# An attention and feed-forward layer on one core: every engine's loops written out as straight code

## The chip, the cores and the metric

The kernel runs on one core of one Trainium2 chip. The metric is the device time of one execution, in microseconds (us). The five engines of a core are called as in the profile: PE (matrix multiplies; PEld are its weight loads), DVE, ACT, POOL and SP. SP issues all transfers.

## The reference

The reference is one pre-norm transformer layer in float32 on x of 4 batches x 1024 rows x 256 columns:

```python
x = x + attn(layernorm(x))
x = x + ffn(layernorm(x))
```

`attn` has 16 heads of 128: q, k, v with biases, rotary turning of q and k, scores / sqrt(128), a causal mask that sets masked scores to 0, and a softmax by magnitude:

```python
max_v = jnp.max(jnp.abs(scores), axis=-1, keepdims=True)
sgn = jnp.sign(scores)
attn_w = sgn * jnp.exp(sgn * scores - max_v)
attn = attn_w / (jnp.sum(jnp.abs(attn_w), axis=-1, keepdims=True) + 1e-06)
```

Then come the values, the output projection and its bias. `ffn` is `down(silu(gate(x)) * up(x))` with a hidden width of 704 and integer weights that are brought to float by a zero point and a scale per row.

## The kernel before

Each float32 operand of a matmul is split into a high and a low part, and `product` (line 389) issues three matmuls for each product. PE transposes the tiles that a later matmul needs with their other side ahead (line 448).

The work is one long software pipeline, written by hand for each engine apart. Each engine has its own program in its own block function, and engines meet only at semaphores: `wait_ge(semaphore, value)` before an instruction, `.then_inc(semaphore, 1)` behind it. The values are counts since the start of the kernel, so each grows with the batch, the iteration and the slot.

One **slot** handles one tile: 128 query rows of one head, 8 tiles a head, 32 slots (`SLOTS`) for an **iteration** of 4 heads. Within a slot the stages of several tiles are interleaved: PE computes the scores of tile s+2 (`scores`), transposes the weights of tile s-1 (`transposes`), and on odd or even slots multiplies with the values (`weigh_values`) or with the output weights (`project_out`); in some slots it also projects q, k or v of the next head (`project_qk`, `project_v`). ACT takes signs, exponentials and sums; DVE the maxima (`maxima`, line 810), the low parts (line 729), the rotary products (`rotate_parts`, lines 774 and 775) and the accumulation (`accumulate`, line 831); POOL masks, multiplies and adds. SP swaps halves of q and k by DMA (`swap`, line 329) and loads weights.

A batch has 4 iterations. On each engine a batch is laid out in the same way: a head of the batch (first projections, 5 slots), then a loop of 3 iterations (`Fori(0, ITERS - 1)`, the inner loop), then the 4th iteration written out on its own because its end differs, then the feed-forward part, 12 units of gate, up and down products. Round that stands a loop of 4 batches (`Fori(0, BATCH)`, the outer loop). So the inner loop's branch goes back twice in each batch and falls through once, and the outer loop's goes back three times. The branch instructions stand on these lines: PE 557 (inner) and 538 (outer), DVE 947 and 911, ACT 688 and 676, POOL 1079 and 1058, SP 355 and 347.

Within the loops the counters b and g are registers, so a value such as `it * SLOTS + tile + 1` is no constant. The engine's own instruction stream computes it before the wait, with an instruction of register arithmetic (ALU_OP or FUSED_REGOPS in the trace; REGISTER_ALU or ISA in the lists of order below).

At the end of a batch DVE's last work is `output(1)` (lines 980 and 984), which scales and adds the last half of the feed-forward result; its first work of the next batch is `first_rotate_parts(0)` and `(1)` (lines 774 and 775) on the first two projections of PE, which wait in turn for the normalized input of the next batch (`norm_low`, line 729). Behind the rotary products stand SP's swap, then POOL's additions and PE's first scores of the batch.

Of the kernel before, what the change touches and what calls it, by code (L numbers as in the profile page):

```python
# [25 lines left out]
BATCH, SEQ, DM = 4, 1024, 256  # L26
# [6 lines left out]
ITERS = HEADS // ITER_HEADS  # L33
# [62 lines left out]
def pj_at(slot, last):  # L96

    if slot < 0 or slot % TILES not in PJ_SLOTS or (last and slot >= SLOTS - TILES):
        return None  # L100
    head, c = slot // TILES + 1, PJ_SLOTS.index(slot % TILES)
    return 4 * head + c, head, c
# [11 lines left out]
def build(nc, x, w_attn, biases, bo, rope_cos, rope_sin, w_gu, w_dn, s_gu, s_dn, ident, out):  # L114
    with ExitStack() as ctx:
# [134 lines left out]
        def w_split_at(slot):  # L250

            if slot < FIRST_SLOT:
                return None
            for chunk, at in enumerate(W_SPLIT_SLOTS):
                if slot >= at and (slot - at) % (2 * TILES) == 0:
                    return (slot - at) // (2 * TILES), chunk
            return None
# [29 lines left out]
        def take_waits(eng):  # L287

            eng.sem_inc(passed, 1)
# [4 lines left out]
        @block.sync  # L294
        def _(sp):
            def load_weights(n, m, chunk, ring):

                at, size = W_CHUNK * chunk, W_CHUNK
                sp.wait_ge(ws_lo, n + 1)
                src = w_attn[m:m + 1, :, at:at + size] if isinstance(m, int) else w_attn[bass.ds(m, 1), :, at:at + size]  # L300
                take_waits(sp)
                sp.dma_start(w_stage[:, ring, :], src.rearrange("a p n -> (a p) n")).then_inc(ws_in[ring], 16)

            def load_biases(m, ring):
                src = biases[m:m + 1, :, :] if isinstance(m, int) else biases[bass.ds(m, 1), :, :]
                sp.dma_start(bias_sb[:, ring, :], src.rearrange("a p n -> (a p) n")).then_inc(bias_in[ring], 16)

            sp.dma_start(xn, x[0, :, :].rearrange("(t p) d -> p t d", p=P)).then_inc(x_in, 16)
            sp.dma_start(id_sb[:, :], ident).then_inc(ident_in, 16)  # L310
            load_biases(0, 0)
            for chunk in range(WS_RING):
                load_weights(chunk, 0, chunk, chunk)
            for dst, src in ((cos_t[:, :], rope_cos), (sin_t[:, :], rope_sin), (bo_sb[:, :], bo),
                             (sdn_sb[:, :], s_dn), (sgu_sb[:, :, :], s_gu)):
                sp.dma_start(dst, src).then_inc(const_in, 16)
            load_biases(1, 1)
            for n in range(WS_RING, 2 * W_CHUNKS):
                load_weights(n, n // W_CHUNKS, n % W_CHUNKS, n % WS_RING)
            sp.sem_inc(y_out, 16)  # L320

            def swap(n, c):

                sp.wait_ge(qk_lo, n + 1 if c == SWP_RING else n - c + SWP_RING)
                take_waits(sp)
                sp.wait_ge(parts_done, n + 1)
                r, part = c % SWP_RING, PART_RING + c % PART_RING
                for h in range(2):
                    sp.dma_start(swp[64 * h:64 * h + 64, r, :], raw[64 - 64 * h:128 - 64 * h, part, :])\
                        .then_inc(swap_in[c], 16)  # L330

            def slot(s, it, g, last):
                pj = pj_at(s - 1, last)
                if pj:
                    swap(it * ITER_PJ + pj[0], pj[2])

                ws = w_split_at(s + 2)
                if ws and s + 2 <= LAST_SLOT:
                    k, chunk = ws
                    m = k if last else g * 2 + k + 2  # L340
                    if chunk == 0:
                        sp.wait_ge(parts_done, it * ITER_PJ + 4 * (2 * k + 2))
                        take_waits(sp)
                        load_biases(m, k % 2)
                    load_weights(it * ITER_WS + W_CHUNKS * (k + 2) + chunk, m, chunk, chunk % WS_RING)

            with sp.Fori(0, BATCH) as b:
                for c in range(4):
                    swap(b * BATCH_PJ + c, c)
                sp.wait_ge(y_out, b * (16 * 2) + 16)  # L350
                take_waits(sp)
                sp.dma_start(acc[:, :, :], x[bass.ds(b, 1), :, :].rearrange("a (t p) d -> p (a t) d", p=P)).then_inc(acc_in, 16)
                for s in range(FIRST_SLOT):
                    slot(s, b * ITERS, None, False)
                with sp.Fori(0, ITERS - 1) as g:
                    for s in range(FIRST_SLOT, FIRST_SLOT + SLOTS):
                        slot(s, b * ITERS + g, g, False)
                for s in range(FIRST_SLOT, LAST_SLOT + 1):
                    slot(s, b * ITERS + ITERS - 1, None, True)
                    if s == GU_LOAD_SLOT:  # L360

                        sp.wait_ge(qk_lo, b * BATCH_PJ + BATCH_PJ + SWP_RING)
                        for n in range(GU_CHUNKS):
                            sp.dma_start(fw_stage[n].bitcast(I32), fw[n][0]).then_inc(fw_in[n], 16)
                    if s == DN_LOAD_SLOT:
                        sp.wait_ge(fw_lo, b * len(fw) + GU_CHUNKS)
                        for n in range(GU_CHUNKS, len(fw)):
                            src = fw[n][0]
                            sp.dma_start(fw_stage[n][:, 0:src.shape[1]].bitcast(I32), src).then_inc(fw_in[n], 16)

                x_next = x[bass.ds((b + 1) % BATCH, 1), :, :]
                sp.wait_ge(lt_ready, b * (4 * KD) + 4 * KD)
                sp.dma_start(xn, x_next.rearrange("a (t p) d -> p (a t) d", p=P)).then_inc(x_in, 16)
                for c in range(2):
                    sp.wait_ge(y_done, b * 4 + 2 * c + 2 + Y_RING)
                    take_waits(sp)
                    sp.dma_start(out[bass.ds(b, 1), HALF * c:HALF * (c + 1), :].rearrange("a (t p) d -> p (a t) d", p=P),
                                 acc[:, 4 * c:4 * c + 4, :]).then_inc(y_out, 16)
            sp.wait_ge(y_out, 16 * 2 * BATCH + 16)
            sp.wait_ge(x_in, 16 * (BATCH + 1))  # L380
            sp.wait_ge(acc_in, 16 * BATCH)
# [3 lines left out]
        def _(pe):  # L385
# [149 lines left out]

            pe.wait_ge(ident_in, 16)
            norm_transposes(0, range(2 * KD), LN1_BANKS)
            with pe.Fori(0, BATCH) as b:
                pe.wait_ge(lt_lo, b * (4 * KD) + 2 * KD + TP_RING)
                pe.wait_ge(ws_lo, b * (ITERS * ITER_WS) + W_CHUNKS - 1 + WS_RING)  # L540

# [12 lines left out]
                bank_user[0] = (vraw_ready, b * BATCH_VP + 4)  # L554
                for s in range(FIRST_SLOT):
                    slot(s, b * ITERS, False)
                with pe.Fori(0, ITERS - 1) as g:
                    it = b * ITERS + g
                    bank_user[0] = (parts_done, it * ITER_PJ + pj_at(FIRST_SLOT - 1, False)[0] + 1)
                    for s in range(FIRST_SLOT, FIRST_SLOT + SLOTS):  # L560
                        slot(s, it, False)
# [25 lines left out]
        def _(act):  # L587
# [85 lines left out]
                norm_root(half, half)  # L673
            norm_high(0, range(2 * KD), LN1_BANKS)
            act.wait_ge(const_in, 16 * CONSTS)
            with act.Fori(0, BATCH) as b:
                for c in range(2):
                    v_high(b * BATCH_VP + c, 0, c)
                    qk_high(b * BATCH_PJ + c, c, 0)
# [5 lines left out]
                v_high(b * BATCH_VP + 3, 0, 3)  # L685
                for s in range(FIRST_SLOT):
                    slot(s, b * ITERS, False)
                with act.Fori(0, ITERS - 1) as g:
                    for s in range(FIRST_SLOT, FIRST_SLOT + SLOTS):
                        slot(s, b * ITERS + g, False)  # L690
                for s in range(FIRST_SLOT, LAST_SLOT + 1):
# [34 lines left out]
        def _(dve):  # L726
# [181 lines left out]
            for n in range(W_CHUNKS - 1, ITER_WS):  # L908
                first_weights(n)
            dve.wait_ge(const_in, 16 * CONSTS)  # L910
            with dve.Fori(0, BATCH) as b:
                def first_v_bias(unit):
                    v_bias(b * BATCH_VP + unit, 0, first_v_bank(unit))

# [29 lines left out]
                            nc.vector.tensor_tensor(acc[:, t, :], acc[:, t, :], bo_sb[:, :], ALU.add).then_inc(acc_init, 1)  # L944
                dve.wait_ge(acc_init, b * TILES + TILES)
                take_waits(dve)
                with dve.Fori(0, ITERS - 1) as g:
                    for s in range(FIRST_SLOT, FIRST_SLOT + SLOTS):
                        slot(s, b * ITERS + g, False)
                for s in range(FIRST_SLOT, LAST_SLOT + 1):  # L950
# [55 lines left out]
        def _(pool):  # L1006
# [48 lines left out]
                if not (last and s + 2 >= SLOTS):  # L1055
                    mask_signs(s + 2, it)

            with pool.Fori(0, BATCH) as b:
                def first_add(c):
                    rotate_add(b * HEADS + 1, c)  # L1060

# [14 lines left out]
                first_low(3)  # L1076
                for s in range(FIRST_SLOT):
                    slot(s, b * ITERS, False)
                with pool.Fori(0, ITERS - 1) as g:
                    for s in range(FIRST_SLOT, FIRST_SLOT + SLOTS):  # L1080
                        slot(s, b * ITERS + g, False)
                for s in range(FIRST_SLOT, LAST_SLOT + 1):
# [53 lines left out]
```

## Time and profile before

| | us |
|---|---|
| median of 3 runs | 2394.9 (2393.06 to 2395.13) |
| the profiled execution, its own time | 2392.14 |
| the profiled execution, span of the trace | 2390.4 |
| PE busy | 2196.2 (92%) |
| DVE busy | 2023.7 (85%) |
| ACT busy | 1719.8 (72%) |
| POOL busy | 1596.6 (67%) |
| mean granted TensorE clock | 0.978 |

The span runs from the first to the last instruction of the program; the profiled execution's own time is 1.7 us more. Register arithmetic, branches, waits and DMA issues belong to an engine's instruction stream and do not count as busy; in the chain of waits their time has a q behind the engine's name (DVEq), and time in which an engine waited for nothing that the profile shows is called issue. The instruction count of 50624 includes all of them.

### The profile page before, as it was taken

The numbers are of one execution on the slowest core, as the hardware profiler recorded it, in microseconds if no ns is written. First come the engines' busy times: TensorE is split into PE (matmuls) and PEld (weight loads), VectorE is DVE, ScalarE is ACT, GpSimd is POOL, SyncE is SP. The second block draws the span as 40 slices with busy tenths as digits, with TensorE's granted clock in tenths as the row PEclk, the third lists the DMA queues.
The fourth block names the chain that finished last, engine by engine and source line by source line (L and its number), as shares of the span: only waits on it lengthen the run. The fifth ranks groups of instructions, "written<-read, shape, count | busy, mean of one in ns | idle before, by whom it ended". The sixth has DMA issues, their size and how long they took to land.

```text
span 2390.4 us, 50624 instructions
## 1 busy us (share of the span) xinstructions
PE 2196.2 (92%) x14352; PEld 1956.1 (82%) x14352; DVE 2023.7 (85%) x4936; ACT 1719.8 (72%) x3651; POOL 1596.6 (67%) x1608
## 2 busy tenths in 40 slices
PE   5999999988899999998989999999798999999978
PEld 4888888877688888887778888888786888888867
DVE  6899999985799898998479999999757999899974
ACT  2887878783488777888358787778745878777863
POOL 3777777771577777876267777777526777777742
PEclk8999999999899999999989999999998999999999
DMA  4221222221222222222022122222202222112221
GB/s 123 53 57 48 56 57 56 50 69 45 59 52 57 54 54 52 52 56 80 27 71 54 48 53 55 56 52 56 71 28 70 56 57 52 50 52 56 56 67 36
DMA packets 83626, 134.73 MB, mean 56 GB/s; under 512 B 11792, under 2 KB 29840, under 8 KB 83344
## 3 DMA queue, kind: packets, MB, share of 16 engines
q1 hardware_dynamic: 83344, 131.26, 20.7%
q8 instruction: 142, 2.33, 0.4%
q14 instruction: 140, 1.15, 0.2%
HBM read 59.91 MB, written 4.19 MB: 27 GB/s over the span
## 4 chain that ended last, share of the span: by engine, by line
PE 50%; issue 22%; DVE 16%; POOL 6%; ACT 4%; DMA 1%; DVEq 1%; POOLq 0%; SPq 0%; ACTq 0%
PE zp L389 18%; PE mb L389 16%; PE sc L389 10%; PE tp L448 6%; DVE e_sb L810 4%; POOL v_sb L1086 3%; DVE raw L775 3%; ACT sg L606 2%; DVE raw L774 2%; DVE wt L729 1%; POOL e_sb L1041 1%; DVE acc L831 1%; POOL sg L1022 1%; DVE zt L729 1%; DVE wqkv L794 1%
## 5 line engine op out<-in xcount | busy, mean ns | idle before, releaser
L1041 POOL TENSOR_TENSOR e_sb<-e_sb,sg 128x128 f32<-128x128 f32 (+7 forms) x512 | 707.6, 1382 | 191.2 <-ACT e_sb L612 188.8
L389 PE MATMUL sc<-qk 128*128 128x512 f32 (+2 forms) x2304 | 557.6, 369 | 15.9 <-DVE neg_max L816 9.3
L389 PE MATMUL zp<-wt,v_sb 128*128 128x256 f32 x3840 | 515.6, 288 | 18.6 <-DVE acc L831 16.7
L389 PEld LDWEIGHTS zp<-wt,v_sb 128*128 128x128 f32 x3840 | 495.4, 195 | 39.1 <-issue 23.8
L729 DVE TENSOR_TENSOR wt<-tp,wt 128x512 fp32r<-128x512 f32 (+3 forms) x768 | 400.7, 549 | 61.0 <-ACT wt L589 55.9
L612 ACT ACTIVATE e_sb<-e_sb,neg_max 128x128 f32<-128x128 f32 (+7 forms) x512 | 397.7, 777 | 56.4 <-DVE neg_max L816 55.9
L810 DVE CUSTOM_DVE_ANT_0 e_sb<-sc,sg 128x128 f32<-128x128 f32 (+7 forms) x512 | 384.2, 750 | 62.5 <-POOL sg L1022 59.6
L389 PEld LDWEIGHTS sc<-qk 128*128 128x128 f32 x2304 | 378.3, 191 | 69.2 <-DVE neg_max L816 11.5
L606 ACT ACTIVATE sg<-sc 128x128 bf16<-128x128 f32 (+7 forms) x512 | 335.1, 654 | 102.4 <-PE sc L389 102.0
L589 ACT ACTIVATE wt<-tp 128x512 fp32r<-128x512 f32 (+3 forms) x768 | 346.8, 487 | 85.9 <-PE tp L448 77.7
L389 PE MATMUL mb<-xt,wqkv 128*128 128x512 f32 x1440 | 381.9, 401 | 19.3 <-DVE raw L775 14.2
L1029 POOL TENSOR_TENSOR swp<-swp,raw 128x512 f32<-128x512 f32 x256 | 332.8, 1300 | 88.9 <-DMA swp<-raw 86.2
L1034 POOL TENSOR_TENSOR qk<-swp,qk 128x512 fp32r<-128x512 f32 x256 | 362.9, 1418 | 28.2 <-ACT qk L589 3.6
L448 PE MATMUL tp<-id_sb,e_sb 128*128 128x128 f32 x2304 | 341.9, 276 | 32.4 <-issue 13.8
L617 ACT ACTIVATE sg<-e_sb 128x129 bf16<-128x129 f32 (+7 forms) x512 | 348.0, 680 | 0.0
L448 PEld LDWEIGHTS tp<-id_sb,e_sb 128*128 128x128 f32 x2304 | 272.2, 142 | 72.5 <-issue 26.5
L1022 POOL TENSOR_SCALAR_AFFINE_SELECT sg<-sg 128x128 bf16<-128x128 bf16 x512 | 159.1, 311 | 249.7 <-ACT sg L606 246.9
L389 PEld LDWEIGHTS mb<-xt,wqkv 128*128 128x128 f32 x1440 | 258.1, 191 | 69.5 <-DVE raw L775 19.7
L389 PE MATMUL zp<-wo,zt 128*128 128x256 f32 x1536 | 233.1, 287 | 46.2 <-DVE zt L729 45.6
L389 PEld LDWEIGHTS zp<-wo,zt 128*128 128x128 f32 x1536 | 203.4, 189 | 70.2 <-DVE zt L729 39.0
L589 ACT ACTIVATE zt<-zp 128x256 fp32r<-128x256 f32 x256 | 97.6, 381 | 196.0 <-PE zp L389 196.0
L831 DVE SCALAR_TENSOR_TENSOR acc<-zp,rinv,acc 128x256 f32<-128x256 f32 x512 | 222.2, 475 | 14.4 <-issue 8.3
(75 smaller groups left out, 2850.3 us busy)
## 6 DMA issues: line engine op xcount, KB each, us to landing
swp<-raw SPq DMA_DIRECT2D x512, 128.0 KB, 2.3
w_stage<-w_attn SPq DMA_DIRECT2D x136, 256.0 KB, 3.1
e_sb<-x SPq DMA_DIRECT2D x5, 1024.0 KB, 5.3
bias_sb<-biases SPq DMA_DIRECT2D x34, 130.0 KB, 2.1
acc<-x SPq DMA_DIRECT2D x4, 1024.0 KB, 5.4
out<-acc SPq DMA_DIRECT2D x8, 512.0 KB, 3.6
swp<-w_gu SPq DMA_DIRECT2D x8, 352.0 KB, 3.3
raw<-w_gu SPq DMA_DIRECT2D x8, 352.0 KB, 5.0
```

What stands on the lines that cost most here:

```text
L389: last = nc.tensor.matmul(dst, stat[a], mov[c], start=start and n == 0, stop=stop and n == 2, skip_group_check=not check)
L448: last = nc.tensor.transpose(tp[:, n % TP_RING, P * j:P * (j + 1)], e_tile(tile)[:, P * k:P * (k + 1)], id_sb[:, :])
L589: return nc.scalar.activation(dst, src, ACT.Copy)
L606: nc.scalar.activation(sg_tile(tile), sc[:, tile % 2, 0:keys], ACT.Sign).then_inc(sign_ready, 1)
L612: nc.scalar.activation(e, e, ACT.Exp, bias=neg_max[:, tile % TILES:tile % TILES + 1]).then_inc(exp_ready, 1)
L617: nc.scalar.activation(used_sg_tile(tile), eps_and_e_tile(tile), ACT.Abs, accum_out=row_sum[:, tile % 16:tile % 16 + 1]).then_inc(sum_done, 1)
L729: return nc.vector.tensor_tensor(dst, whole, high.bitcast(F32), ALU.subtract)
L810: nc.vector.tensor_tensor_reduce(e_tile(tile), sc[:, tile % 2, 0:keys], sg_tile(tile), SCORE_SCALE, 0.0, ALU.mult, ALU.max, row_max[:, i:i ...
L831: last = nc.vector.scalar_tensor_tensor(row, zp[:, 256 * j:256 * (j + 1)], rinv[:, at + j:at + j + 1], row, ALU.mult, ALU.add)
L1029: nc.gpsimd.tensor_tensor(swp[:, ring, :], swp[:, ring, :], raw[:, c % PART_RING, :], ALU.add).then_inc(rot_done, 1)
L1034: nc.gpsimd.tensor_tensor(qk[:, ring, c % 2, 1, at], swp[:, c % SWP_RING, :], qk[:, ring, c % 2, 0, at].bitcast(F32), ALU.subtract).then_i ...
L1041: nc.gpsimd.tensor_tensor(e, e, sg_tile(tile), ALU.mult).then_inc(w_ready, 1)
```

## The change

All ten loops (an inner and an outer one on each of five engines) become loops of the program that builds the kernel. Each engine's 16 iterations and 4 batches stand one behind the other as straight code, and every wait compares with a constant. Nothing else differs: the same instructions on data and the same transfers, in the same order on each engine.

```diff
@@ -344,7 +344,7 @@
-            with sp.Fori(0, BATCH) as b:
+            for b in range(BATCH):
@@ -352,7 +352,7 @@
-                with sp.Fori(0, ITERS - 1) as g:
+                for g in range(ITERS - 1):
                     for s in range(FIRST_SLOT, FIRST_SLOT + SLOTS):
                         slot(s, b * ITERS + g, g, False)
@@ -535,7 +535,7 @@
             pe.wait_ge(ident_in, 16)
             norm_transposes(0, range(2 * KD), LN1_BANKS)
-            with pe.Fori(0, BATCH) as b:
+            for b in range(BATCH):
                 pe.wait_ge(lt_lo, b * (4 * KD) + 2 * KD + TP_RING)
@@ -554,7 +554,7 @@
-                with pe.Fori(0, ITERS - 1) as g:
+                for g in range(ITERS - 1):
                     it = b * ITERS + g
@@ -908,7 +908,7 @@
             dve.wait_ge(const_in, 16 * CONSTS)
-            with dve.Fori(0, BATCH) as b:
+            for b in range(BATCH):
@@ -944,7 +944,7 @@
-                with dve.Fori(0, ITERS - 1) as g:
+                for g in range(ITERS - 1):
                     for s in range(FIRST_SLOT, FIRST_SLOT + SLOTS):
                         slot(s, b * ITERS + g, False)
...
```

ACT and POOL get the same two lines.

What becomes of the instructions is seen in the order of each engine's program. First DVE where one batch ends and the next begins. Before, the end of the outer loop's body, and then the body's beginning, to which the branch goes back:

```order
L980 TENSOR_TENSOR vraw<-tp,sdn_sb 128x256 [waits y_done]
L980 TENSOR_TENSOR vraw<-tp,sdn_sb 128x256
L984 TENSOR_TENSOR acc<-acc,vraw 128x512 [waits y_scaled]
L911 REGISTER_ALU
L911 COMPARE_AND_BRANCH
```

```order
L911 ISA
L922 ISA [waits bias_in0]
L767 REGISTER_ALU [waits y_done]
L774 SCALAR_TENSOR_TENSOR raw<-sc,bias_sb,sin_t 128x512 [waits pj_ready,rot_done]
L775 SCALAR_TENSOR_TENSOR raw<-sc,bias_sb,cos_t 128x512
```

With the change the same place reads:

```order
L980 TENSOR_TENSOR vraw<-tp,sdn_sb 128x256 [waits y_done]
L980 TENSOR_TENSOR vraw<-tp,sdn_sb 128x256
L984 TENSOR_TENSOR acc<-acc,vraw 128x512 [waits y_scaled]
L774 SCALAR_TENSOR_TENSOR raw<-sc,bias_sb,sin_t 128x512 [waits rot_done,pj_ready,bias_in0,y_done]
L775 SCALAR_TENSOR_TENSOR raw<-sc,bias_sb,cos_t 128x512
```

The branch and four register instructions are gone between lines 984 and 774, and their waits stand with line 774.

Then PE at the end of an iteration in the inner loop, where the branch of line 557 stands. Before, the end of the body and the body's beginning:

```order
L471 REGISTER_ALU [waits z_lo]
L389 MATMUL zp<-wo,zt 128x256 [waits ws_lo]
L389 MATMUL zp<-wo,zt 128x256 x5
L398 REGISTER_ALU
L389 MATMUL mb<-xt,wqkv 128x512 [waits parts_done]
L389 MATMUL mb<-xt,wqkv 128x512 x5
L557 REGISTER_ALU
L557 COMPARE_AND_BRANCH
```

```order
L557 ISA
L445 ISA [waits w_ready]
L448 MATMUL tp<-id_sb,e_sb 128x128 [waits wt_lo]
L448 MATMUL tp<-id_sb,e_sb 128x128 x3
L445 REGISTER_ALU
```

With the change:

```order
L389 MATMUL zp<-wo,zt 128x256 [waits ws_lo,z_lo]
L389 MATMUL zp<-wo,zt 128x256 x5
L389 MATMUL mb<-xt,wqkv 128x512 [waits parts_done]
L389 MATMUL mb<-xt,wqkv 128x512 x5
L448 MATMUL tp<-id_sb,e_sb 128x128 [waits wt_lo,w_ready]
L448 MATMUL tp<-id_sb,e_sb 128x128 x3
```

Here the branch and five register instructions are gone; two waits that stood with two instructions (w_ready with the register instruction, wt_lo with the matmul) now stand in front of one matmul.

## Rows read from the trace of the kernel before

**Rows 1.** The page: the span, and parts 1 and 4 (busy time; chain by engine)

```profile
span 2390.4 us, 50624 instructions
PE 2196.2 (92%) x14352; PEld 1956.1 (82%) x14352; DVE 2023.7 (85%) x4936; ACT 1719.8 (72%) x3651; POOL 1596.6 (67%) x1608
PE 50%; issue 22%; DVE 16%; POOL 6%; ACT 4%; DMA 1%; DVEq 1%; POOLq 0%; SPq 0%; ACTq 0%
```

**Rows 2.** Windows: length, busy us of PE, PEld, DVE, ACT, POOL; PEclk, DMA share, GB/s

```profile
195.00:300.00 105.00, 101.71 (x704) 92.48 (x703) 96.19 (x241) 85.35 (x186) 82.01 (x83) 1.00 0.21 54
613.30:620.10 6.80, 4.90 (x12) 3.84 (x13) 2.25 (x5) 1.28 (x1) 0.00 (x0) 0.50 0.26 83
1494.00:1497.40 3.40, 3.40 (x13) 2.97 (x12) 3.29 (x8) 1.75 (x4) 0.16 (x1) 0.50 0.00 0
```

**Rows 3.** PE's timeline where a loop's branch goes back: start, duration [idle before <-releaser]

```profile
309.75 0.97 PE L389 MATMUL zp<-wo,zt 128*128 128x256 f32 x6 [0.60 <-DVE zt L729]
313.78 0.76 PE L448 MATMUL tp<-id_sb,e_sb 128*128 128x128 f32 x5 [1.69 <-issue]
321.31 0.86 PE L389 MATMUL mb<-wqkv,xt 128*128 128x256 f32 x5 [0.26 <-DVE raw L775]
```

**Rows 4.** PE's timeline at the same work where that branch falls through

```profile
435.41 0.97 PE L389 MATMUL zp<-wo,zt 128*128 128x256 f32 x6 [0.60 <-DVE zt L729]
445.74 1.69 PE L389 MATMUL mb<-wqkv,xt 128*128 128x256 f32 x12 [0.26 <-DVE raw L775]
```

**Rows 5.** PE's timeline at one more branch that goes back

```profile
1488.62 0.97 PE L389 MATMUL zp<-wo,zt 128*128 128x256 f32 x6 [0.60 <-DVE zt L729]
1501.10 1.10 PE L389 MATMUL mb<-wqkv,xt 128*128 128x256 f32 x7
```

**Rows 6.** Instructions of lines 557 and 538: count, ns min/median/max, first and last start

```profile
L557 PEldq COMPARE_BRANCH  x12: 79/3452/3832, 184.4 to 2206.3; - x12
L538 PEldq COMPARE_BRANCH  x4: 76/3756/3918, 611.1 to 2382.2; - x4
```

**Rows 7.** PE's own waits, whole span: us in total, times, longest

```profile
PE tp L448 <- issue: 13.8, 8, 2.0
PE sc L389 <- issue: 7.7, 3, 2.6
PE sc L389 <- DVE neg_max L816: 9.3, 8, 1.9
PE tp L448 <- POOL e_sb L1041: 7.5, 17, 1.6
```

**Rows 8.** Timelines of PE and DVE between the first two batches

```profile
612.34 0.28 PE L389 MATMUL tp<-wt,v_sb 64*128 64x256 f32 x1
615.20 5.30 PE L389 MATMUL sc<-xt,wqkv 128*128 128x512 f32 x12 [2.59 <-issue]
614.96 0.69 DVE L984 TENSOR_TENSOR acc<-acc,vraw 128x512 f32<-128x512 f32 x1
620.73 0.75 DVE L774 SCALAR_TENSOR_TENSOR raw<-sc,bias_sb,sin_t 128x512 f32<-128x512 f32 x1 [5.08 <-PE sc L389]
```

**Rows 9.** The chain between the first two batches: start, us, what

```profile
615.04 0.06 DVEq L911
615.11 2.82 issue
618.09 2.40 issue
```

**Rows 10.** Instructions of line 808 (DVE): one line's register arithmetic

```profile
L808 DVEq ALU_OP  x492: 40/40/40, 46.8 to 2302.2; - x164
```

**Rows 11.** The page, part 3: DMA queues that carry instructions: packets, MB, share

```profile
q8 instruction: 142, 2.33, 0.4%
q14 instruction: 140, 1.15, 0.2%
```

**Rows 12.** DVE's own waits from 445 to 605 us, its last row

```profile
DVE acc L831 <- issue: 0.2, 1, 0.2
```

More of the change, by code:

```diff
@@ L675, in _ @@
             act.wait_ge(const_in, 16 * CONSTS)
-            with act.Fori(0, BATCH) as b:
+            for b in range(BATCH):
                 for c in range(2):
@@ L687, in _ @@
                     slot(s, b * ITERS, False)
-                with act.Fori(0, ITERS - 1) as g:
+                for g in range(ITERS - 1):
                     for s in range(FIRST_SLOT, FIRST_SLOT + SLOTS):
@@ L910, in _ @@
             dve.wait_ge(const_in, 16 * CONSTS)
-            with dve.Fori(0, BATCH) as b:
+            for b in range(BATCH):
                 def first_v_bias(unit):
@@ L946, in _ @@
                 take_waits(dve)
-                with dve.Fori(0, ITERS - 1) as g:
+                for g in range(ITERS - 1):
                     for s in range(FIRST_SLOT, FIRST_SLOT + SLOTS):
@@ L1056, in slot @@
                     mask_signs(s + 2, it)
-            with pool.Fori(0, BATCH) as b:
+            for b in range(BATCH):
                 def first_add(c):
@@ L1078, in _ @@
                     slot(s, b * ITERS, False)
-                with pool.Fori(0, ITERS - 1) as g:
+                for g in range(ITERS - 1):
                     for s in range(FIRST_SLOT, FIRST_SLOT + SLOTS):
```

## The prediction

> **What bounds the kernel now.** I read the page first. PE is busy for 92% of the span and half of the chain that ended last is PE; DVE follows with 85% and 16% [rows 1]. A window inside an iteration, away from any branch, shows how tight it is there: in 105 us PE works for 101.7 us and DVE for 96.2 us, at a granted clock of 1.00, the upper of TensorE's two levels, 2.4 GHz [rows 2]. So within an iteration there are 3.3 us of PE idleness to be had, and what this change can win must lie mostly elsewhere: where the span is 2390.4 us but PE works for 2196.2 us.
>
> Next I asked for the branch lines themselves. PE's inner branch runs 12 times: it takes 79 ns at the least and 3452 ns in the median; the outer one runs 4 times, 76 ns at the least, 3756 ns in the median [rows 6]. The kernel tells which is which: the inner branch falls through in 4 of 12 cases, the outer in 1 of 4. So a branch that goes back costs PE's instruction stream about 3.5 us, and one that falls through costs nothing. PE's list of waits shows what of it reaches the matmuls: 8 waits of the transposes (line 448), 13.8 us in total, and 3 waits of the first projections, 7.7 us in total, are put down to issue, that is, to no other engine [rows 7]. Eight and three are just the branches that go back.
>
> **The inner branch.** A wait of PE isn't yet lost time, so I compare two places with the same work, one where the branch goes back and one where it falls through. From the start of the six matmuls of line 389 ahead of the branch to the projection of v behind it, the first takes 321.31 - 309.75 = 11.56 us [rows 3], the second 445.74 - 435.41 = 10.33 us [rows 4]. Of the 1.69 us that PE idled [rows 3], 1.23 us lasts. At one branch there is more: 1501.10 - 1488.62 = 12.48 us [rows 5], 2.15 us over the fall-through, because the granted clock is at 0.50, the lower level, 1.2 GHz, for 3.4 us just behind PE's pause there [rows 2]. Straight code runs like the fall-through in all eight places: 7 x 1.23 + 2.15 = 10.8 us. Bounds: 8 x 1.23 = 9.8 us if that clock drop comes again by chance, and the whole 13.8 us of PE's waits [rows 7]. I take 10.8, since it is measured on the same work. What is late next at these places is what ends PE's later idleness in either case, DVE's rotary product, with 0.26 us [rows 3, 4].
>
> **The outer branch.** Here PE and DVE both stand still. PE's last matmul of a batch ends at 612.34 + 0.28 = 612.62 us and its first of the next begins at 615.20, 2.59 us later, for nothing but issue [rows 8]. DVE ends its last addition at 614.96 + 0.69 = 615.65 and starts the first rotary product at 620.73, 5.08 us later [rows 8]. In those 5 us the chain runs through DVE's stream: after the branch at 615.04 come 2.82 us and, two register instructions later, 2.40 us in which it waited for nothing that the profile shows [rows 9]. PE's twelve matmuls take 5.30 us until 620.50 and so release DVE at the same moment; they are that slow because the granted clock is 0.50 from 613.3 to 620.1 us, right after PE's pause [rows 2, 8].
>
> Without branches PE can start at 612.6 (the input it needs was made earlier, since the row gives no other releaser). Were the clock to fall all the same, the first projection would be ready after half of 5.30 us, at 615.3, and the second at 617.9. DVE would then start the first product at 615.7, 5.0 us earlier than now, and the second 4.2 us earlier (it now follows the first by two products of under 0.75 us each, so at about 622.1 [rows 8]). SP's swap and POOL's additions follow these two, so the head of the batch moves by 4.2 to 5.0 us; I take 4.6, three times: 13.8 us. Bounds: only PE's own 2.59 us come off (7.8 us in all), or all of DVE's 5.08 us (15.2 us). What is late next is DVE's output(1), which ends at 615.65 whatever PE does. ACT, POOL and SP branch too, but they wait for DVE here; I cost their branches at nothing, and DVE's and PE's earlier work is their cover only as long as the chain runs through those two.
>
> **The register arithmetic.** One line on DVE alone, 808, runs 492 such instructions of 40 ns, 19.7 us [rows 10], and there are several such lines on each engine. All these go. But the streams run ahead of the engines, and the chain gives DVE's stream 1% of the span, 24 us, and the streams of POOL, SP and ACT 0% [rows 1]. That 24 us also holds the waits that stay and the branches counted above, so it is the far bound. On the other side, the change puts two waits before one matmul where one was carried by a register instruction; PE's matmuls that ended such waits late are few, 8 for neg_max and 17 for e_sb [rows 7], and 25 times 40 ns, an instruction's price by [rows 10], is a loss of 1 us. I take a gain of 1.5 us, near the small end, because PE's 3.3 us of idleness in 105 us [rows 2] leaves no room for more within an iteration.
>
> **The sum.** 10.8 + 13.8 + 1.5 = 26.1 us. The profiled execution took 2392.1 us, so it would take 2366.0; the median of the runs is 2.8 us above that execution, so I forecast a median of 2368.8 us, 1.1% faster.
>
> **The rivals.**
>
> *The batch boundary gives only PE's part.* SP, POOL or the second projection holds the head of the batch, and 2.59 us come off three times: 10.8 + 7.8 = 18.6 us, a median of 2376.3. For it: PE's slow matmuls release DVE now [rows 8], and the clock may stay low. Against it: half of them suffice for DVE's first product. Chance 0.17.
>
> *The register arithmetic is worth its far bound.* The loops of dependence between PE, DVE, POOL and ACT each pass several streams; 24 us more than in my sum without its 1.5: 10.8 + 13.8 + 24 = 48.6 us, a median of 2346.3. For it: 22% of the chain is issue [rows 1]. Against it: PE is hardly idle inside an iteration [rows 2]. Chance 0.13.
>
> *A branch is cheap, and its 3.5 us hide a wait that comes back.* PE's pause would then be taken over by a wait for another engine, and only the branch's own 79 ns [rows 6], 16 times, 1.3 us, come off: 2393.6, no change. Against it: at the fall-through there is no such wait [rows 4]. The Trainium skill, Advanced Engine Details and Errata, section Control Flow Timing, gives a compare-and-branch about 108 ns, by which 16 of them would be 1.7 us on an engine, an estimate from that page. Chance 0.05, because only the branches that fall through are near such a price, and those that go back are forty times as long [rows 6].
>
> *Straight code arrives too late, and the kernel is slower.* Now ACT's and POOL's short loops may use the same code again; afterwards all code is new. Instructions come by two queues, 142 packets of 16.4 KB and 140 of 8.2 KB, 3.48 MB for 50624 instructions or 69 bytes each [rows 1, 11]. So 8.2 KB is about 120 instructions, and DVE's 4936 busy ones alone need 41 packets. If each were asked for only when the last was used up, at the 2.6 us that DVE stood still for such an arrival (between 2.40 and 2.82 [rows 9]), DVE would lose 107 us, the rest would gain 26, and the median would be 2394.9 + 81 = 2476. It decides when a packet's instructions run in less time than the next takes to come. On DVE 120 of them take 49 us (2023.7 us by 4936 each, times 120 [rows 1]), and in the 160 us from 445 to 605 us, where DVE meets no branch, all its idleness by issue is 0.2 us [rows 12]. The code there is straight already. Chance 0.05.
>
> That the change leaves loops behind can be excluded: no compare-and-branch is left in the lists of order.
>
> **How the numbers follow.** My forecast has 0.60, the rivals 0.17, 0.13, 0.05 and 0.05. A measurement of this kernel can tell about 0.2%, 4.8 us, from no change. Forecast and the first two rivals are faster: 0.90; the cheap branch is the same: 0.05; late code is slower: 0.05. The range takes in the forecast with its bounds, the first rival with the low bound of the inner branch and a lost microsecond (9.8 + 7.8 - 1 = 16.6 us, 2378.3) and, at the low end, the second rival: 2346 to 2379. It leaves out late code, the cheap branch and a part of the second rival.
>
> **What would show it.** PE's list of waits should lose both issue rows of [rows 7]; the work of [rows 3] should take 10.3 us in all 12 places; DVE should go from line 984 to line 774 in under 0.5 us instead of 5.08, and the clock drop at 1494 us should be gone. The packets of instructions should become fewer. A row of issue waits on DVE or PE at places that repeat every 50 or 20 us would show late code. The forecast is wrong if PE's idleness inside an iteration changes by much from 3.3 us in 105 us, or if the batch boundary still holds DVE for over 2 us.

## The result, and the profile after

The changed kernel took 2368.4 us in the median of 4 runs (2366.76 to 2371.22), the kernel before, run beside it, 2395.0 us (4 runs, 2393.06 to 2396.78): 0.989 of its time, 95% interval 0.9873 to 0.9907. The forecast was 2368.8 us.

The page of the changed kernel, its span and of parts 1, 3 and 4 the lines that answer to [rows 1, 11]:

```profile
span 2366.1 us, 43500 instructions
PE 2182.7 (92%) x14352; PEld 1948.4 (82%) x14352; DVE 2021.8 (85%) x4936; ACT 1721.1 (73%) x3651; POOL 1597.5 (68%) x1608
q8 instruction: 116, 1.90, 0.3%
q14 instruction: 108, 0.88, 0.1%
PE 55%; DVE 24%; ACT 10%; issue 7%; POOL 2%; DMA 1%; SPq 0%; POOLq 0%; DVEq 0%; ACTq 0%
```

The work on the engines is the same; some 7100 instructions of the streams are gone, and issue has fallen from 22% of the chain to 7%. In the list of PE's waits the issue rows of [rows 7] are gone; these lead it now, and of DVE's list the second pair is all that is put down to issue (us in total, times, longest):

```profile
PE zp L389 <- DVE zt L729: 45.6, 70, 2.1
PE mb L389 <- DVE raw L775: 34.1, 84, 0.6
PE zp L389 <- DVE acc L831: 23.4, 36, 4.3
...
DVE raw L774 <- issue: 1.6, 4, 0.4
DVE acc L831 <- issue: 0.8, 2, 0.4
```

PE's timeline at the work of [rows 3], then DVE's and PE's at the batch boundary of [rows 8]:

```profile
308.34 0.98 PE L389 MATMUL zp<-wo,zt 128*128 128x256 f32 x6 [0.53 <-DVE zt L729]
310.54 0.71 PE L448 MATMUL tp<-id_sb,e_sb 128*128 128x128 f32 x5
318.80 1.67 PE L389 MATMUL mb<-wqkv,xt 128*128 128x256 f32 x12 [0.34 <-DVE raw L775]
...
611.66 0.69 DVE L984 TENSOR_TENSOR acc<-acc,vraw 128x512 f32<-128x512 f32 x1
612.48 0.75 DVE L774 SCALAR_TENSOR_TENSOR raw<-sc,bias_sb,sin_t 128x512 f32<-128x512 f32 x1
...
609.25 3.01 PE L389 MATMUL sc<-xt,wqkv 128*128 128x512 f32 x12
```

The first stretch takes 318.80 - 308.34 = 10.46 us where it took 11.56. DVE goes on after 0.13 us where it stood still for 5.08. PE begins the next batch before DVE has ended the last one, and its twelve matmuls take 3.01 us, at a granted clock of 1.00, where they took 5.30 at 0.50.

Three windows (columns as in [rows 2]): inside an iteration, round the place where the clock fell before (1494 us, now some 15 us earlier), and in the head of the second batch:

```profile
195.00:300.00 105.00, 101.70 (x708) 92.90 (x707) 96.15 (x240) 84.50 (x184) 80.92 (x82) 1.00 0.22 54
1437.00:1537.00 100.00, 96.91 (x659) 87.43 (x657) 90.52 (x225) 80.47 (x176) 76.56 (x78) 1.00 0.22 56
626.50:636.70 10.20, 7.83 (x20) 5.53 (x21) 8.45 (x23) 5.73 (x13) 5.87 (x7) 0.50 0.19 54
```

Inside an iteration nothing has changed (101.7 us of PE's work in 105), and the clock drop at 1494 us is gone. In the batch's head the clock still falls to 0.50; the kernel before has such a stretch there too, besides the one between the batches:

```profile
633.80:640.60 6.80, 5.08 (x13) 3.00 (x11) 5.18 (x12) 2.49 (x6) 5.37 (x6) 0.50 0.32 110
```

**Where the time came from.** I cut both traces into the same stages, by lines 984 and 774 on DVE, line 1041 on POOL (its product for a tile, 32 in an iteration) and the first matmul of the feed-forward part. An iteration is counted from a tile in its middle to the same tile of the next one, so that the branch lies inside:

| stage | saved, us |
|---|---|
| the 8 iterations whose branch went back | 10.73 |
| the 4 that fell through | -1.05 |
| DVE's last addition to its first rotary product, 3 times | 14.79 |
| first rotary product to first tile, 4 times | **-4.07** |
| last tile to feed-forward part, 4 times | 3.44 |
| all the rest | 0.21 |
| to the end of DVE's last addition | 24.05 |

The span itself is 24.2 us shorter; the last 0.2 lie behind DVE's last addition. The fourth row, about 1.02 us lost in every batch, stood in no term of the sum. ACT's timelines show it, before:

```profile
613.48 1.28 ACT L589 ACT_TABLE_LOAD   x1 [2.08 <-issue]
...
636.71 0.61 ACT L589 ACTIVATE v_sb<-vraw 128x512 fp32r<-128x512 f32 x1
637.23 0.39 ACT L612 ACTIVATE e_sb<-e_sb,neg_max 128x128 f32<-128x128 f32 x1
```

and with the change:

```profile
628.45 0.61 ACT L589 ACTIVATE v_sb<-vraw 128x512 fp32r<-128x512 f32 x1
629.08 1.28 ACT L612 ACT_TABLE_LOAD   x1
630.37 0.40 ACT L612 ACTIVATE e_sb<-e_sb,neg_max 128x128 f32<-128x128 f32 x1
```

Both kernels load ACT's function table 21 times. Four of these loads have moved: they stood at the head of the loop over the batches, where ACT waits anyway (line 589), and now stand just ahead of a batch's first Exp (line 612), so that the Exp follows v_sb after 1.92 us, not 0.52. The Trainium skill, ScalarE activation tables: per-element evaluation and per-set limits, section Table sets in the compiler and the runtime, says that the loads are placed per block of code, by the longest run. These rows agree: with the loop gone the block goes on, and the table of the work before stays until the Exp needs another. It could have been read ahead, from the order of ACT's instructions, of which no part stands ahead of the prediction. Before, at the head of the loop:

```order
L676 UNCONDITIONAL_BRANCH
L676 ISA
L589 ACT_TABLE_LOAD
L589 ACTIVATE v_sb<-vraw 128x512
```

and with the change:

```order
L589 ACTIVATE v_sb<-vraw 128x512
L612 ACT_TABLE_LOAD
L612 ACTIVATE e_sb<-e_sb,neg_max 128x128
```

### The profile page after: what moved, and what is told of

Its sections match the earlier page's. It is cut to its first block, busy times and chain, and to the rows that moved or that the text cites. A ratio compares the mean times of both kernels' runs of the same rounds, so it can differ in the third digit from the quotient of the medians.

```text
span 2366.1 us, 43500 instructions
## 1 busy us (share of the span) xinstructions
PE 2182.7 (92%) x14352; PEld 1948.4 (82%) x14352; DVE 2021.8 (85%) x4936; ACT 1721.1 (73%) x3651; POOL 1597.5 (68%) x1608
## 4 chain that ended last, share of the span: by engine, by line
PE 55%; DVE 24%; ACT 10%; issue 7%; POOL 2%; DMA 1%; SPq 0%; POOLq 0%; DVEq 0%; ACTq 0%
PE zp L389 18%; PE sc L389 15%; PE mb L389 14%; PE tp L448 6%; DVE e_sb L810 5%; DVE raw L775 4%; DVE raw L774 3%; ACT sg L606 3%; DVE wt L729 3%; PE tp L389 2%; DVE acc L831 2%; ACT e_sb L612 2%; ACT wt L589 1%; ACT qk L589 1%; DVE zt L729 1%
```

## Experiments

The runs come in four groups, the changed kernel's first ones and three of experiments. The three ran on three chips, so each time stands beside the kernel before of its own group; the expectations start from 2395.0 us. Where the text gives stages, they are those of the table above: **gap** is the end of DVE's last addition to its first rotary product (mean of 3), **head** first rotary product to first tile (4), **back** an iteration whose branch goes back in the kernel before (8), **fall** one that falls through (4).

| kernel | time | before | ratio, 95% | gap | head | back | fall |
|---|---|---|---|---|---|---|---|
| before (first group) | | 2395.0 | | 5.06 | 17.39 | 125.84 | 124.49 |
| changed (first group) | 2368.4 | 2395.0 | 0.9873-0.9907 | 0.13 | 18.41 | 124.50 | 124.75 |
| PE, DVE straight | 2367.8 | 2391.8 | 0.989-0.9921 | 0.13 | 17.33 | 124.78 | 124.26 |
| PE straight | 2391.9 | 2391.8 | 0.999-1.0008 | 4.97 | 17.38 | 125.81 | 124.69 |
| DVE straight | 2380.1 | 2391.8 | 0.9938-0.9965 | 2.68 | 18.05 | 124.96 | 124.43 |
| early Exp | 2366.8 | 2391.8 | 0.9884-0.9914 | 0.13 | 17.33 | 124.54 | 124.01 |
| inner straight | 2379.1 | 2391.6 | 0.9935-0.9966 | 5.03 | 17.35 | 124.35 | 124.35 |
| outer straight | 2380.8 | 2391.6 | 0.994-0.997 | 0.13 | 18.97 | 125.84 | 124.49 |
| ACT, POOL, SP straight | 2395.7 | 2391.6 | 1.001-1.0029 | 5.07 | 18.36 | 125.87 | 124.43 |
| announced | 2384.2 | 2391.6 | 0.9954-0.9979 | 2.80 | 17.71 | 124.67 | 125.62 |
| changed, again | 2369.6 | 2392.4 | 0.9887-0.9917 | 0.13 | 18.41 | 124.52 | 124.61 |
| ACT's batches kept | 2365.4 | 2392.4 | 0.9873-0.9904 | 0.13 | 17.33 | 124.51 | 124.60 |
| early Exp, again | 2366.7 | 2392.4 | 0.9879-0.9909 | 0.13 | 17.33 | 124.57 | 124.31 |
| announced late | 2371.7 | 2392.4 | 0.9899-0.9926 | 0.39 | 17.36 | 124.66 | 125.22 |

**Which engine's loops.** Of the kernel before, the loops of some engines alone are written out, in this way (PE's lines; the other engines' are alike):

```diff
-            with pe.Fori(0, BATCH) as b:
+            for b in range(BATCH):
...
-                with pe.Fori(0, ITERS - 1) as g:
+                for g in range(ITERS - 1):
```

PE's and DVE's:

> Only PE's and DVE's loops are written out; ACT, POOL and SP keep theirs. Theory (the time came from PE and DVE waiting for their code at a taken branch, and the change lost 4.1 us again because ACT's load of its function table moved from the hidden loop head to just before a batch's first Exp): all of the gain without that loss, 2368.4 - 4.1 = 2364.3 us, and the table load is seen at the head of a batch as in the kernel before. Rival (the branches or the register arithmetic of the other three engines count too): ACT's wait of about 2.5 us at each of the three batch boundaries comes onto the path, 2368.4 + 3 x 2.5 = 2376 us or more.

PE's alone:

> Only PE's loops are written out. Theory (PE and DVE each wait for code, side by side, and either wait alone is enough to hold the boundary): nothing is gained between batches, since DVE's 5 us from the end of one batch's output to the next rotary stay; at the eight inner branches DVE still waits 2.8 us where PE waited 3.5 us, so 0 to 1 us each: 2395.0 - (0 to 8), near 2391 us. Rival (PE's wait alone carries the inner branches, as the predicted sum had it): 2395.0 - 10.7 = 2384 us or less.

DVE's alone:

> Only DVE's loops are written out. Theory (both waits hold the boundary): between batches DVE is free 5 us earlier but the first projection on PE still pauses, so 1 to 2.5 us each are gained there, 3 to 7.5; at the inner branches PE's 3.5 us stay, so 0 to 0.5 us each: near 2395.0 - 6 = 2389 us. Rival (DVE's wait alone carries the boundaries): 14.8 us between batches and most of 10.7 us at the inner branches, 2370 us. Together with the run in which PE's loops alone are written out the gains should add up to well under the 30 us expected of both.

ACT's, POOL's and SP's:

> Only the loops of ACT, POOL and SP are written out; PE and DVE keep theirs. Theory (their branches are hidden, and straight code on ACT moves the table load onto the path): no gain, a loss of up to 1 us per batch, 2395 to 2399 us. Rival (their branches or register arithmetic cost time): 2390 us or less.

PE alone gains nothing anywhere, DVE alone 11.7 us, both 24.0: half of the gain is had only when both go. That PE's wait carries the inner branches is refuted; my own theory was off too, since at the inner branches DVE alone gains 125.84 - 124.96 = 0.88 us each, where I expected 0 to 0.5. DVE's timeline behind that branch, in the kernel before, with PE straight and with DVE straight:

```profile
314.40 0.88 DVE L831 SCALAR_TENSOR_TENSOR acc<-zp,rinv,acc 128x256 f32<-128x256 f32 x2 [0.91 <-issue]
```

```profile
313.62 0.88 DVE L831 SCALAR_TENSOR_TENSOR acc<-zp,rinv,acc 128x256 f32<-128x256 f32 x2 [1.05 <-issue]
```

```profile
311.54 0.86 DVE L831 SCALAR_TENSOR_TENSOR acc<-zp,rinv,acc 128x256 f32<-128x256 f32 x2
```

DVE is already behind there, and its 0.9 to 1.1 us last, while most of PE's idleness would have come anyway. Between batches it is otherwise: with DVE straight the gap is still 2.68 us, and the batch's head 0.7 us longer, because PE's first projection still comes late. PE's and DVE's timelines there, with DVE straight:

```profile
613.30 5.30 PE L389 MATMUL sc<-xt,wqkv 128*128 128x512 f32 x12 [2.68 <-issue]
616.46 0.75 DVE L774 SCALAR_TENSOR_TENSOR raw<-sc,bias_sb,sin_t 128x512 f32<-128x512 f32 x1 [2.80 <-PE sc L389]
```

The run with ACT, POOL and SP straight is the clearest. It gains nothing and loses 4.1 us, 0.97 in each head: the moved table load alone. With PE and DVE straight the load is back at the head of the loop, as expected, but the time isn't 4 us better than the changed kernel's: an iteration whose branch went back takes 124.78 us, not 124.5. So the inner loops that ACT, POOL and SP keep seem to cost some 0.27 us, eight times, once those of PE and DVE are gone. This run doesn't tell their branches from their register arithmetic; the kernel with the inner loops alone straight, below, keeps nearly all of that arithmetic at 124.35 us, which speaks for the branches.

**Which loop.** On all five engines, the inner or the outer one alone (PE's inner one is shown):

```diff
-                with pe.Fori(0, ITERS - 1) as g:
+                for g in range(ITERS - 1):
```

> The inner loops of all five engines are written out, the loops over the batches stay. Theory (a taken branch of the inner loop costs 1.2 to 2.5 us, one that falls through nothing): 2395.0 - 10.7 (eight branches) + 1.0 (the straight iterations after the last branch were 0.25 us longer each) = 2385.3 us; the outer boundaries cost what they cost before. Rival (the two kinds of loop share one cost, for example that all code is pushed out by the longer body): the outer boundaries grow and the gain is under 5 us, 2390 us or more.

> The loops over the batches of all five engines are written out, the inner loops stay. Theory: 2395.0 - 14.8 (three boundaries, DVE) - 3.4 (the end of a batch's attention to its feed-forward part, gained in the changed kernel) + 4.1 (table load now at the first Exp of a batch) = 2381 us; with the table load still at a batch's head 2377 us; the eight inner branches still cost 1.2 us each. Rival (the 3.4 us belong to the inner loops): 2384 us.

12.5 us and 10.8 us, together 23.2 us, where the whole change gave 22.8 and 26.6: the two loops don't share a cost. Of the inner one 125.84 - 124.35 = 1.49 us come from each of eight iterations, 11.9 us, more than the 9.7 expected in all. The four that fall through take 124.35 us too, while the changed kernel's take 124.5 to 124.75; why its iterations are longer by 0.15 us or more stays open.

The outer one's gap went as expected, but two of its four heads took 20.07 and 19.03 us, where the others took 18.4. In these two a transfer of SP's swap lands 4.2 and 3.3 us after its issue, against 2.3 in the median of all 512. The chain of that kernel passes through both:

```profile
1204.80 4.21 DMA swp<-raw
1790.58 3.29 DMA swp<-raw
```

At both times a packet of instructions is on its way, and so it is for every one of the 26 swaps of this trace that took over 3 us, but also for 102 of the 486 others; no run tried this apart.

```diff
-            with pe.Fori(0, BATCH) as b:
+            with nc.Fori(0, BATCH, engines=(pe.engine,), hint_back_edge=True) as b:
...
-                with pe.Fori(0, ITERS - 1) as g:
+                with nc.Fori(0, ITERS - 1, engines=(pe.engine,), hint_back_edge=True) as g:
```

 Rival (the register arithmetic or the change of program flow itself costs the time): 2392 to 2396 us. If the announcement comes too early to stay or too late to help, in between, with the inner branches and the batch boundaries told apart in the trace.

In the second of these kernels a loop of the same kind lets its body place the announcement, and that of the outer loop stands behind the inner loop, in the feed-forward part:

```diff
+            with hinted_loop(nc, pe, "pe_batch", BATCH) as (b, announce):
...
                 gate_up(0, b)
                 gate_up(1, b)
+                announce()
```

> The kernel before with all loops, with the branches of PE and DVE announced as in the earlier run, but the branch back to the next batch is announced in the feed-forward part, behind the inner loop, instead of at the top of the batch. Theory (in the earlier run the announcement of the inner loop took the place of the one of the outer loop, so the outer jump still fetched its code, 3.3 to 3.7 us on PE and 2.9 us on DVE): the outer branch falls to about 0.25 us on PE as the inner ones did, the boundary from the end of the output to the next rotary from 2.8 us to under 1 us; with about 0.9 us of later start given back 3 x 2 to 3 x 3 us less than the 0.9967 of the earlier run, 0.993 to 0.994 of the kernel before. Rival (an announcement serves only short jumps or loops that it heads): 0.9967 again, the outer branch on PE over 3 us.

PE's branches in the first of them, inner then outer, to be read beside [rows 6]:

```profile
L557 PEldq COMPARE_BRANCH  x12: 80/221/265, 184.4 to 2196.0; - x12
L538 PEldq COMPARE_BRANCH  x4: 84/3460/3694, 610.7 to 2373.5; - x4
```

and in the second:

```profile
L572 PEldq COMPARE_BRANCH  x12: 80/221/259, 183.6 to 2184.4; - x12
L82 PEldq COMPARE_BRANCH  x4: 83/346/373, 609.4 to 2361.8; - x4
```

An announced jump takes 0.22 to 0.37 us instead of 3.4 to 3.9. So the wait is for the code at the target, not for the branch or the registers. The Trainium skill, Runtime: NRT & Kernel Launch, section Instruction fetch mechanics, says that a taken branch to code outside the resident pages waits for its fetch, without a number for the wait; these rows agree. In the first kernel the outer jump stayed slow, 3.46 us in the median, and the whole gained 7.4 us, not the 23 or more expected. With the outer announcement behind the inner loop the outer jump is quick too. Placed ahead of it, the announcement had been lost; whether the inner loop's took its place, as the theory had it, or it came too early, these runs don't tell apart. An announcement isn't free where the jump isn't taken. DVE's timeline some 16 us behind such a branch, with announcements and, at the same work, in the kernel before:

```profile
452.99 1.29 DVE L729 TENSOR_TENSOR wt<-tp,wt 128x512 fp32r<-128x512 f32 x2 [1.89 <-issue]
```

```profile
453.26 1.29 DVE L729 TENSOR_TENSOR wt<-tp,wt 128x512 fp32r<-128x512 f32 x2 [0.19 <-ACT wt L589]
```

DVE stands still for 1.89 us, and each iteration that falls through takes 1.1 us longer (125.62 against 124.49). That the announced code pushed out what comes next is my reading; no run tried it apart.

The late announcement also bounds the register arithmetic. Every register instruction is still there, and its iterations take 124.66 us against 124.5 in straight code: 0.16 us, the quicker jump included, 1.3 us over eight; outside these iterations I have no such comparison. The kernel with the inner loops alone straight goes further: 7312 of the 7580 instructions of register arithmetic (ALU_OP and FUSED_REGOPS) still run in it, and yet its iterations, at 124.35 us, are shorter than those of straight code. Inside an iteration the register arithmetic costs no time that shows. The chain of the kernel announced late, by engine:

```profile
PE 51%; issue 21%; DVE 16%; POOL 6%; ACT 4%; DMA 1%; DVEq 1%; POOLq 0%; ACTq 0%; SPq 0%
```

Issue still has 21% of the chain, as in [rows 1], though only 2371.7 - 2369.6 = 2.1 us separate this kernel from the changed one of the same group. The share is no measure of what can be won.

**The table load.** Straight code with one more instruction at the top of each batch, into a scratch tile, and one wait for its input ahead of the loop:

```diff
+            act.wait_ge(ident_in, 16)
             for b in range(BATCH):
+                nc.scalar.activation(warm[:, :], id_sb[:, 0:1], ACT.Exp)
```

> The changed kernel with one addition: at the top of each batch ACT applies Exp to one column of the identity into a scratch tile, so that the function table is loaded there, where ACT waits anyway. Theory (the table load of 1.28 us before the first Exp of a batch is on the path in the changed kernel): about 1 us less in each of the four batches, 2368.4 - 4.1 = 2364.3 us; the stretch from the first rotary to the first tile shrinks by 1 us to what it was before. Rival (the load is hidden by the wait for PE or DVE, and the 4 us come from straight code or from the clock at a batch's start): 2368.4 us, no change.

Then, on one chip, stand the changed kernel again, ACT's loop over the batches put back, and the early Exp again:

> The changed kernel once more, as it is, as the measure for the two that follow on the same chip. Both theories: 0.989 of the kernel before, 1 us lost from the first rotary to the first tile in each batch (18.4 us against 17.4).

```diff
-            for b in range(BATCH):
+            with act.Fori(0, BATCH) as b:
```

> The changed kernel with one loop put back: ACT's loop over the batches. Nothing is added. Theory (the function table is loaded at the head of ACT's loop and hidden there, and before the first Exp where the code is straight): 18.4 us from the first rotary to the first tile become 17.4 us again in all four batches, 4 us less than the changed kernel of the same call, and no cost from ACT's branch. Rival (the table load matters only where it falls on the path by chance, or ACT's branch costs what the table load saved): within 1 us of the changed kernel.

> The straight code with an Exp at the top of each batch, as in the earlier run, this time beside the changed kernel on one chip. Theory: 4 us less than the changed kernel of this call, like the kernel in which ACT keeps its loop over the batches. Rival: the traces' 4 us come back in later stages and the time is within 1 us of the changed kernel.

ACT's timeline with its loop over the batches kept:

```profile
609.23 1.28 ACT L589 ACT_TABLE_LOAD   x1 [1.97 <-issue]
...
627.61 0.61 ACT L589 ACTIVATE v_sb<-vraw 128x512 fp32r<-128x512 f32 x1
628.13 0.39 ACT L612 ACTIVATE e_sb<-e_sb,neg_max 128x128 f32<-128x128 f32 x1
```

The load is hidden again and the Exp follows after 0.52 us. In both kernels the head is 17.33 us in the mean, 1.08 less than the changed kernel's. In time, where 4 us were expected of each, ACT's loop kept takes 4.2 us less than the changed kernel of its group (2363.46 to 2366.50 against 2367.47 to 2371.32, so no run of the one reaches the other), the early Exp 2.9 us with runs that overlap. That is 0.1 to 0.2%, and the intervals of the ratios overlap; the stage is shown, a faster kernel only likely. The version with ACT's loop kept has the lowest ratio of the study, 0.9888, which is not clear of the changed kernel's 0.9890 in the first group.

**What changes from run to run.** The stage from last tile to feed-forward part, which seemed to gain 3.44 us, lost 1.98 in the changed kernel's second trace. Its windows in the first trace, batches 1 and 2:

```profile
534.22:552.90 18.68, 10.97 (x73) 9.90 (x71) 13.29 (x35) 9.24 (x18) 2.31 (x1) 0.91 0.16 56
1117.31:1137.17 19.86, 13.10 (x79) 12.24 (x77) 13.46 (x35) 9.47 (x18) 2.31 (x1) 0.81 0.16 53
```

and in the second trace, batch 1:

```profile
534.32:555.61 21.29, 14.21 (x74) 13.23 (x72) 13.51 (x35) 9.25 (x18) 2.31 (x1) 0.68 0.14 49
```

The same work takes 18.68, 19.86 or 21.29 us as the granted clock is 0.91, 0.81 or 0.68. So the gain there does not belong to the change. The loss at the iterations that fall through isn't steady either: they take 124.0 to 124.75 us in the kernels with PE and DVE straight, 124.49 before.

## Why the prediction was right

The mechanism held: a branch that goes back stops PE and DVE until the code at its target is there, and straight code hardly does. The forecast was a gain of 2395.0 - 2368.8 = 26.2 us; 26.6 were measured, and 22.8 in the last group. That the first came within half a microsecond is luck: 4.07 us that no term foresaw were lost, and 3.44 were won in a stage that lost 1.98 in the next trace.

- **The inner branch**, 10.8 us: 10.73 in the first trace; 11.9 with the inner loops alone. The price was measured at two places with the same work, so it held (the work of [rows 3] takes 10.46 to 10.55 us at all twelve places, where 10.3 were expected), although one sentence under it failed: "Of the 1.69 us that PE idled, 1.23 us lasts". What lasted was DVE's wait for code; PE's alone is worth nothing while DVE's stays, and PE's adds 124.96 - 124.78 = 0.18 us once it is gone.
- **The outer branch**, 13.8 us: DVE's gap gave 14.79, near the far bound of 15.2, because PE's pause went and with it the fall of the clock, which I had left in place. The rival that only PE's part comes off fell; a boundary like it is seen only where PE's pause stays, with DVE straight: there 5.06 - 2.68 = 2.38 us come off the gap. The same run shows a misreading: that PE's twelve matmuls "release DVE at the same moment". With DVE straight its first product starts 616.46 - 613.30 = 3.16 us after the first of them; in the kernel before it started 620.73 - 615.20 = 5.53 us after, held by DVE's own wait for code.
- **The step that failed**, a term put at nothing: "ACT, POOL and SP branch too, but they wait for DVE here; I cost their branches at nothing". The outer branches do cost nothing, but a loop's head also was where ACT's table load hid: 4.07 us. The inner loops of the three seem to cost some 0.27 us each time once PE and DVE no longer cover them. I had compared the orders of DVE and PE, where the chain runs, and not ACT's, where the load is seen to move.
- **The register arithmetic**, 1.5 us: at most 1.3 in eight iterations with the late announcement, and nothing that shows with the inner loops alone straight. Its far bound, 24 us, and the rival built on it fell: the stages inside the iterations have no such gain.
- **Late straight code**: none. PE has no issue row left, DVE 2.4 us in all, in six places, and the packets of instructions fell from 282 to 224.
- **A cheap branch** fell with the announcements: the wait goes and no other takes its place.

The stages give 24.05 us against the 26.1 of the sum. Of the difference 4.07 are the table load; the others are 1.0 more at the boundary, the two stages that vary from run to run, the register term's 1.5, of which the stages show nothing apart, and the rest (-4.07 + 1.0 - 0.07 + 3.44 - 1.05 - 1.5 + 0.21 = -2.04).

## What to carry to other kernels

Price a loop by its branches that go back over a long body: here each took 3.4 to 3.9 us of PE's stream; straight code won 1.3 to 1.5 us at an inner branch, and 4.9 us of DVE's wait at an outer one. Then ask for each engine apart whether its wait alone holds the place. Straight code removes that; an announced branch removes most of it with the loops kept. Compare the order of every engine, not only of those on the path: what the compiler had placed at a hidden loop head (here a table load) may come to stand on the path, and keeping that one loop, or calling the function early, puts it back.

## What the runs showed of the hardware

- A jump back costs PE 3.4 to 3.9 us unannounced and 0.22 to 0.37 us announced; a branch that falls through takes 76 to 88 ns.
- Where an inner loop's announced jump is not taken, the iteration is 0.7 to 1.1 us longer.
- Two engines' waits for code lie side by side: PE's removal alone gave 0 us, DVE's alone 11.7, both 24.0.
- PE's pause between batches was followed by a granted clock of 0.50, the lower of its two levels, in the kernel before; with the pause gone the clock stayed at 1.00 there. A second stretch at 0.50, in the batch's head, is in both kernels.
